# Second-layer aggregation and output product split into four column groups of two heads

## The diff under test

The four pairs of heads become four column groups (`FOURS` = 4) of 32 rows and 96 channels (`FW`). agg is computed as four sets of matmuls with 32 columns of weights each, all into the same 97 columns of one bank, in partitions 32j to 32j+31; the result holds 128x96 instead of 128x384, and the mask keeps one of two heads. One transpose gives 96x128. MT becomes four matmuls with 96 partitions, 32 columns of weights and 384 streamed columns, into the four partition groups of one bank, where it was a sum of three over 128 partitions. The output weights `wp` are stored as 96 partitions by 4 by 384. ScalarE's copy of the transpose goes from 128x384 to 96x128, and VectorE's scaling of agg from 384 to 96 columns. The values and pooled values carry a column of ones in each of the four blocks. The tables of the order of work are as they were.

```diff
-VW = C + 1
+FOURS, FW = 4, C // 4
...
-        wp = sb("wp", [P, KC, C])
+        wp = sb("wp", [FW, FOURS, C])
...
-        vt1 = sb("vt1", [P, 2, VW])
+        vt1 = sb("vt1", [P, 2, FOURS, FW + 1])
...
-        mts, agg = two[:, 0:C], two[:, C:2 * C]
-        crow = agg[0:64, :]
-        aggt = sb("aggt", [P, KC, P])
-        cent = aggt[:, :, 0:64]
+        mts, agg = two[:, 0:C], two[:, C:C + FW]
+        crow = two[0:64, C:2 * C]
+        cent = sb("cent", [P, KC, 64])[:, :, :]
+        aggt = cent[0:FW, 0:2, :].rearrange("p k n -> p (k n)")
...
-        vcx = sb("vcx", [64, VW])
+        vcx = sb("vcx", [64, FOURS, FW + 1])
...
+            def over_heads(out):
+
+                for j in range(FOURS):
+                    last = mm(out[32 * j:32 * j + 32, 0:C], aggt[:, 32 * j:32 * j + 32], wp[:, j, :], start=True, stop=True)
+                return last
...
                         for hf in range(2):
-                            mm(out[:, 0:VW], simm[:, hf * P:hf * P + P], vt1[:, hf, :], start=(hf == 0), stop=False)
-                        last = mm(out[:, 0:VW], sel_q[:, a, :], vcx[:, :], start=False, stop=True)
+                            for j in range(FOURS):
+                                mm(out[32 * j:32 * j + 32, 0:FW + 1], simm[:, hf * P + 32 * j:hf * P + 32 * j + 32], vt1[:, hf, j, :],
+                                   start=(hf == 0), stop=False)
+                        for j in range(FOURS):
+                            last = mm(out[32 * j:32 * j + 32, 0:FW + 1], sel_q[:, a, 32 * j:32 * j + 32], vcx[:, j, :],
+                                      start=False, stop=True)
...
                     elif kind == "aT":
                         pe.wait_ge(freed_dve, win.freed(win.number(("agg", a)))[1])
-                        for k in range(KC):
-                            last = nc.tensor.transpose(out[:, k * P:k * P + P], agg[:, k * P:k * P + P], ident)
+                        last = nc.tensor.transpose(out[0:FW, 0:P], agg, ident)
                     elif kind == "MT":
                         pe.wait_ge(freed_act, win.freed(win.number(("aT", a)))[1])
-                        for k in range(KC):
-                            last = mm(out[:, 0:C], aggt[:, k, :], wp[:, k, :], start=(k == 0), stop=(k == KC - 1))
+                        last = over_heads(out)
...
-                        ins = nc.scalar.activation(aggt[:, :, :].rearrange("p k n -> p (k n)"), out[:, 0:C], ACT.Copy)
+                        ins = nc.scalar.activation(aggt, out[0:FW, 0:P], ACT.Copy)
...
-                        link(v.reciprocal(rs[:, :], out[:, C:VW]))
-                        v.scalar_tensor_tensor(out=agg, in0=out[:, 0:C], scalar=rs[:, :], in1=mask_hm,
+                        link(v.reciprocal(rs[:, :], out[:, FW:FW + 1]))
+                        v.scalar_tensor_tensor(out=agg, in0=out[:, 0:FW], scalar=rs[:, :], in1=mask_hm,
                                                op0=ALU.mult, op1=ALU.mult).then_inc(freed_dve, 1)
```

More of the change, by code:

```diff
@@ L22 @@
 NORM_EPS2 = 1e-24
-VW = C + 1
+FOURS, FW = 4, C // 4
 KROWS = 98
 RING = 4
-C_ID, C_GA, C_BD, C_MD, C_SEL, C_W16, C_ONE, C_NH = 0, 128, 224, 608, 632, 1144, 1176, 1208
-C_COLS = 1209
+C_ID, C_GA, C_BD, C_MD, C_SEL, C_W16, C_ONE, C_NH = 0, 128, 224, 320, 344, 856, 888, 920
+C_COLS = 921
 VECTOR = ("max", "nm", "qk", "gs1", "gs2", "hs1", "hs2", "proj", "cn", "cb", "nrm", "num", "agg", "MT", "outa", "outb", "bw")
@@ L240, in conv_kernel @@
         grp_avg = cst[:, C_GA:C_GA + 96].rearrange("p (k g) -> p k g", k=KC)
-        mask_hm = cst[:, C_BD:C_BD + C]
+        mask_hm = cst[:, C_BD:C_BD + FW]
         mask_d = cst[:, C_MD:C_MD + 24].rearrange("p (k h) -> p k h", k=KC)
@@ L347, in conv_kernel, with fours @@
         LOOPS = (SAMPLES - 2) // 2
+        def fours(ap):
+            return ap.rearrange("p (j c) -> p j c", j=FOURS)
         def quad_view(ap, q):
@@ L388, in _ @@
             sp.dma_start(cst[:, :], consts).then_inc(const_in, 16)
-            for t, src in ((wqkv, qkv_t), (wproj, proj_t), (wf, wf_t), (wv, wv_t), (wp, wp_t)):
+            for t, src in ((wqkv, qkv_t), (wproj, proj_t), (wf, wf_t), (wv, wv_t)):
                 sp.dma_start(t[:, :, :], src.rearrange("(k p) n -> p k n", p=P)).then_inc(const_in, 16)
@@ L393, in _ @@
                     sp.dma_start(t[:, k:k + 1], src[k * P:k * P + P].rearrange("(p o) -> p o", o=1)).then_inc(const_in, 16)
-            sp.dma_start(agg, bv.rearrange("(o c) -> o c", o=1).to_broadcast((P, C))).then_inc(const_in, 16)
+            sp.dma_start(wp[:, :, :], wp_t.rearrange("(j c) n -> c j n", j=FOURS)).then_inc(const_in, 16)
+            for j in range(FOURS):
+                sp.dma_start(agg[32 * j:32 * j + 32, :], bv[FW * j:FW * j + FW].rearrange("(o c) -> o c", o=1)
+                             .to_broadcast((32, FW))).then_inc(const_in, 16)
             sp.dma_start(nalpha, alpha.rearrange("(o c) -> o c", o=1).to_broadcast((P, 1))).then_inc(const_in, 16)
@@ L485, in group_back @@
                 return last
+            def over_heads(out):
+                for j in range(FOURS):
+                    last = mm(out[32 * j:32 * j + 32, 0:C], aggt[:, 32 * j:32 * j + 32], wp[:, j, :], start=True, stop=True)
+                return last
             def max_rows(out):
                 return nc.tensor.transpose(out[0:16, 0:P], nmx[:, :], ident)
-            pe.wait_ge(const_in, 16 * 18)
+            pe.wait_ge(const_in, 16 * 21)
             pe.wait_ge(const_done, 1)
@@ L717, in _ @@
                     act.wait_ge(work_ready, i + 1)
-                    nc.scalar.activation(aggt[:, :, :].rearrange("p k n -> p (k n)"), out[:, 0:C], ACT.Copy).then_inc(freed_act, 1)
+                    nc.scalar.activation(aggt, out[0:FW, 0:P], ACT.Copy).then_inc(freed_act, 1)
                 elif kind == "qk":
@@ L774, in take @@
                     elif kind == "vc":
-                        ins = nc.scalar.activation(vcx[:, 0:C], out[0:64, 0:C], ACT.Copy)
+                        ins = nc.scalar.activation(vcx[:, :, 0:FW], fours(out[0:64, 0:C]), ACT.Copy)
                     elif kind == "cenT":
@@ L787, in take @@
                     elif kind == "v":
-                        ins = nc.scalar.activation(vt1[:, a % 2, 0:C], out[:, 0:C], ACT.Copy)
+                        ins = nc.scalar.activation(vt1[:, a % 2, :, 0:FW], fours(out[:, 0:C]), ACT.Copy)
                     elif kind == "sT":
@@ L937, in _ @@
                 v.memset(ks[96:98, b, :, :].bitcast(f32), 1.0)
-            v.memset(vt1[:, :, C:VW], 1.0)
-            v.memset(vcx[:, C:VW], 1.0)
-            dve.wait_ge(const_in, 16 * 18)
+            v.memset(vt1[:, :, :, FW:FW + 1], 1.0)
+            v.memset(vcx[:, :, FW:FW + 1], 1.0)
+            dve.wait_ge(const_in, 16 * 21)
             link(v.tensor_scalar(cols[:, 9:11], cols[:, 9:11], -1.0, None, ALU.mult))
@@ L1164, in _ @@
         def _(pool):
-            pool.wait_ge(const_in, 16 * 18)
+            pool.wait_ge(const_in, 16 * 21)
             pool.wait_ge(var0_ready, 1)
@@ L1247, in constants @@
     hm = np.arange(P)
-    c[:, C_BD:C_BD + C] = hm[:, None] // CENT == ch[None, :] // DH1
+    c[:, C_BD:C_BD + FW] = hm[:, None] // CENT % 2 == ch[None, :FW] // DH1
     for q in range(QUADS):
```

## The program it belongs to

```python
# layer 1, after v = Wv x + bv and the similarities of 256 tokens n with 16 centres m, per head and quadrant
idx = jnp.argmax(sim, axis=1)
mask = jax.nn.one_hot(idx, sim.shape[1], dtype=sim.dtype).transpose(0, 2, 1)
sim = sim * mask
v2 = v.reshape(b, c, -1).transpose(0, 2, 1)
agg = (jnp.einsum('bmn,bnc->bmc', sim, v2) + vc) / (sim.sum(-1, keepdims=True) + 1.0)
out = jnp.einsum('bmn,bmc->bnc', sim, agg)
...
out = jnp.einsum('bdhw,od->bohw', out, Wp) + bp[None, :, None, None]
```

## Where the time went without the edit

| what | value |
|---|---|
| median of 3 runs | 4961.91 us (4960.56 to 4962.98) |
| the profiled execution's own time | 4961.32 us |
| its span in the trace | 4959.5 us |
| granted TensorE clock, share of full | 0.985 |
| PE busy (matmul) | 4780.1 us, 96% of the span |
| PEld busy (weight load) | 2685.5 us, 54% |
| DVE / ACT / POOL busy | 3297.1 us (66%) / 2434.4 us (49%) / 3512.8 us (71%) |
| chain of waits, by engine | PE 85%, DVE 5%, issue 4%, ACT 3%, POOL 1% |
| chain of waits, lines that the change touches | L650 2%, L638 2% |

### Profiler output for the unedited kernel

The page is one execution under the profiler, slowest core; times in us unless marked ns, Lnnn a source line. Parts: engine busy times, 40 slices in busy tenths (PEclk is TensorE's granted clock), DMA queues, the critical chain, the costliest instruction groups (busy, mean ns, idle before and its releaser), DMA issues.

```text
span 4959.5 us, 84135 instructions
## 1 busy us (share of the span) xinstructions
PE 4780.1 (96%) x22265; PEld 2685.5 (54%) x22265; DVE 3297.1 (66%) x5735; ACT 2434.4 (49%) x4967; POOL 3512.8 (71%) x1556
## 2 busy tenths in 40 slices
PE   7999999999999999999999999999999999999987
PEld 3445555555555555555555555555555555555545
DVE  4767676676766667666676666666676676766753
ACT  1545445454554545445454454544545454454552
POOL 1887777677776777677777677777777676777781
PEclk8999999999999999999999999999999999999998
DMA  3221131211212121122211212112121221222100
GB/s 97 55 71 42 27 84 35 71 36 48 67 32 71 35 75 47 31 66 53 63 45 27 79 41 70 37 46 65 35 71 35 67 53 33 65 49 57 33 26 13
DMA packets 118526, 254.82 MB, mean 51 GB/s; under 512 B 35201, under 2 KB 39937, under 8 KB 118017
## 3 DMA queue, kind: packets, MB, share of 16 engines
q1 hardware_dynamic: 118016, 248.88, 19.3%
HBM read 71.01 MB, written 25.17 MB: 19 GB/s over the span
## 4 chain that ended last, share of the span: by engine, by line
PE 85%; DVE 5%; issue 4%; ACT 3%; SPq 1%; POOL 1%; DMA 0%; ACTq 0%; DVEq 0%; POOLq 0%
PE bank L460 14%; PE bank L678 13%; PE bank L663 13%; PE bank L467 10%; PE bank L473 6%; PE bank L614 5%; PE bank L592 5%; PE bank L620 4%; PE bank L650 2%; DVE mx L920 2%; PE bank L638 2%; PE bank L625 2%; PE bank L570 1%; PE bank L654 1%; PE bank L632 1%
## 5 line engine op out<-in xcount | busy, mean ns | idle before, releaser
L1222 POOL TENSOR_TENSOR psums<-psums,prob 128x1024 f32<-128x1024 f32 x1152 | 2716.6, 2382 | 466.8 <-ACT prob L835 459.0
L920 DVE TENSOR_REDUCE mx<-bank 128x1 f32<-128x512 f32 x3072 | 1983.1, 676 | 679.6 <-PE bank L460 641.5
L835 ACT ACTIVATE prob<-bank 128x512 f32<-128x512 f32 x3072 | 1619.6, 602 | 609.1 <-PE bank L663 545.0
L663 PE MATMUL bank<-qs,ks 98*128 98x512 f32 x3072 | 1374.3, 448 | 35.4 <-ACT prob L835 26.8
L460 PE MATMUL bank<-ks,qs 96*128 96x512 f32 x3072 | 1378.7, 451 | 27.6 <-DVE mx L920 21.4
L1222 POOL TENSOR_TENSOR psums<-prob 128x1024 f32<-128x1024 f32 x192 | 454.1, 2387 | 796.6 <-PE bank L570 713.1
L678 PE MATMUL bank<-prob,vt 128*32 128x512 f32 x6144 | 828.3, 611 | 0.0
L460 PEld LDWEIGHTS bank<-ks,qs 96*128 96x128 f32 x3072 | 590.9, 192 | 399.0 <-issue 141.8
L663 PEld LDWEIGHTS bank<-qs,ks 98*128 98x128 f32 x3072 | 586.3, 191 | 309.0 <-ACT prob L835 103.7
L467 PE MATMUL bank<-xn,wqkv 128*128 128x512 f32 x1152 | 542.4, 608 | 4.6 <-ACT xn L723 3.9
L1106 DVE RECIPROCAL rden<-rden 128x128 f32<-128x128 f32 x384 | 361.3, 942 | 19.9 <-ACT rden L769 19.0
(11 more groups left out here) (116 smaller groups left out, 3808.0 us busy)
## 6 DMA issues: line engine op xcount, KB each, us to landing
ks<-kst SPq DMA_DIRECT2D x576, 128.0 KB, 2.3
qs<-qst SPq DMA_DIRECT2D x1152, 64.0 KB, 2.0
xc<-x SPq DMA_DIRECT2D x75, 512.0 KB, 3.5
xr<-x SPq DMA_DIRECT2D x51, 512.0 KB, 4.5
y<-xr SPq DMA_DIRECT2D x48, 512.0 KB, 3.6
qs<-nmp SPq DMA_DIRECT2D x192, 8.0 KB, 1.8
wqkv<-qkv_t SPq DMA_DIRECT2D x1, 1728.0 KB, 10.1
cst<-consts SPq DMA_DIRECT2D x1, 604.5 KB, 6.3
```

What stands on the lines that cost most here:

```text
L663: mm(score[(4 * S + h) % 3][:, :], ks[0:KROWS, win.ks(g), h, kb * P:kb * P + P], qs[0:KROWS, (2 * g + half) % 3, h, :], start=True, stop=T ...
L835: nc.scalar.activation(prob[:, (2 * S + h // 2) % 6, (h % 2) * 512:(h % 2) * 512 + 512], score[(4 * S + h) % 3][:, :], ACT.Exp, scale=SCAL ...
L920: return v.tensor_reduce(mx[:, half, i, m % 2:m % 2 + 1], out[:, :], AX.X, ALU.max)
L1222: nc.gpsimd.tensor_tensor(psums[:, p, :], so_far, prob[:, (2 * S + p) % 6, :], ALU.add).then_inc(sum_done, 1)
```

## Measured

The kernel now needs 2.7% less time.

| | before | changed |
|---|---|---|
| median | 4962.44 us (4 runs, 4960.56 to 4964.72) | 4823.99 us (4 runs, 4813.66 to 4849.56) |
| ratio to before | | 0.9728, 95% interval 0.969 to 0.9767 |
| span of the profiled execution | 4959.5 us | 4820.2 us |
| granted TensorE clock in it | 0.985 | 0.980 |
| PE busy / PEld busy | 4780.1 / 2685.5 us | 4618.8 / 2584.5 us |

The changed kernel is faster by 138.5 us. TensorE's matmuls lost 161 us of busy time and its weight loads 101 us, ScalarE lost 19 us, VectorE and GpSimd nothing. The runs of the changed kernel also lie further apart than those of before: the shortest, 4813.66 us, had a mean clock of 0.982, the longest, 4849.56 us, one of 0.977.

A forecast was written before the change was run, and what follows sets the result against it. TensorE, busy for 96% of the span, was taken as the bound. Savings of 2.35 us in each of 64 quadrants gave 150 us; less some 16 and about 10 us, 125 us remained: 4837 us, between 4797 and 4882 us.

The forecast's parts named there:

- about 125 us of 150 us arrive: Whole kernel: 2.35 us saved in each of 64 quadrants, 150 us, less some 16 us swallowed and about 10 us of waits.
- The estimate for MT: MT on TensorE: 1.75 us falls to about 0.7 us, and the set ahead gains 0.1 us; 1.15 us saved per quadrant.
- The transposes: TensorE's transposes: two of three go, at 0.17 us each by busy time and less by pitch; 0.2 us saved per quadrant.
- the term that was mis-sized: Agg on TensorE: six passes of 385 columns, about 1.75 us, become 0.6 to 1.0 us; about 1.0 us saved per quadrant.
- The new form itself: Narrow agg on TensorE: six rounds of 97 columns, 24 instructions with their weight loads, 0.6 to 1.0 us in all.
- the 0.08 to 0.15 us a round: Narrow agg on TensorE: assumed time of each of its six rounds, since 24 instructions with weight loads must be issued.
- MT's gain in the first quadrant would be swallowed: Step after MT, once per sample: TensorE already waits there for VectorE's output update, 25.9 us in all; some 16 us lost.
- waits would take 10 us more: TensorE's further waits, place not named: they may grow by about 10 us.

## Looking back

### Why the prediction was right in sum, and where its terms were off

**TensorE's time carries the gain: shown.** The forecast was that matmuls on four column groups run side by side, that TensorE bounds the kernel, and that about 125 us of 150 us arrive, giving 4837 us. Measured were 4823.99 us against 4962.44 us, 138.5 us less. The main cause is TensorE's shorter time in agg and MT: from its start to the second piece behind it, agg fell from 2.67 to 1.09 us and MT from 2.27 to 1.10 us. With agg alone computed at full width again, the kernel took 4929.11 us, 105 us more, of which about 12 us are due to additional instructions on VectorE. With the readers on VectorE and ScalarE made as wide as before (617 and 483 ns instead of 318 and 269 ns), it took 4839.31 us, and its ratio to before (0.9736 to 0.9768) overlaps that of the changed kernel (0.969 to 0.9767): the shorter copies do not carry it. MT at its old width alone was not run; its share is read from the steps of the trace.

**MT and the transposes: about right.** The estimate for MT was 1.15 us in each of 64 quadrants, with 0.1 us of that from the set of weighted values ahead. By the steps (from one set of weighted values to the next) it was 1.29 us in the first quadrant and 0.95 us in the others. There a full-width piece stands directly ahead of MT, and in the second quadrant that piece took 1.39 us where it took 1.29 us: MT gained nothing from its neighbour there, and lost 0.1 us. The transposes saved 0.22 us where 0.2 us was forecast, but almost nothing in the third quadrant.

**Agg: the term that was mis-sized.** The prediction put old agg at 1.75 us, by the passes of MT, and its saving at 1.0 us; it counted the 0.1 us from the set of weighted values ahead for MT alone, and agg has such a set ahead of it too. In the trace of before, agg took 2.33 us to the next piece, and it saved 1.69 to 1.71 us in the second and third quadrant, 1.53 us in the fourth, and 1.15 us in the first, by median steps, together some 6.1 us a sample instead of 4. Its third matmul had 64 partitions among matmuls of 128 and 96: with the same matmul filled up to 128 partitions, streamed columns unchanged, the kernel before fell by 24.9 us, 0.39 us a quadrant. This agrees with what the Trainium skill says in "TensorEngine Tiling (Array Packing)", section Key Properties, that a change of the tiling mode drains TensorE; the 0.39 us would then be the price for there and back, though no run sets the draining apart. The new form itself was estimated well: 0.6 to 1.0 us, measured 0.75 us, though the 0.08 to 0.15 us a round behind it (0.11 us measured) had no row to rest on.

**The loss: larger than forecast, and in another quadrant.** The prediction held that MT's gain in the first quadrant would be swallowed in the next step, where TensorE already waited for VectorE's output update, some 16 us, and that waits would take 10 us more. That step of it failed: the step of the first quadrant's MT gained 1.29 us and the next one lost only 0.09 us. The output update on VectorE stands behind a comparison of two SBUF tiles, and the comparison ended 0.28 us behind an addition of GpSimd's, before the change and after it. Ahead of these additions GpSimd had been idle for 1.42 us in the kernel before, so they came earlier along with TensorE, and the wait in that step hardly grew (1.59 to 1.68 us in the first sample). The losses lay elsewhere, and there were two.

- In the second quadrant's output step (the step behind MT's, with the product with the similarities), which became 0.49 us longer in most samples and 3.7 us longer in 5 of 15 (23.6 us in all). Here GpSimd had been idle for only 0.44 us, MT ahead of it gained 0.95 us, and the additions began 0.49 us later within the step: half of MT's gain was swallowed here, as the prediction had expected it of the first quadrant. The comparison, and the next VectorE instruction behind it, ended behind these additions, and with them the step became longer: in the usual samples it ended 2.75 us behind the second addition, as in the kernel before. In 5 samples the comparison, 0.58 us long before and 1.09 us in the usual case now, took 3.41 us, as it ended only behind the second addition. In those 5 samples TensorE waited 2.45 us for the update, and behind that wait its clock fell to half (1.2 GHz); in the other 10 it did not fall.

  The Trainium skill tells of this meeting in "SBUF — State Buffer", section SBUF: two separate sides: a VectorE instruction with two SBUF inputs and a GpSimd instruction that reads SBUF lock each other out for a whole instruction. The ends of the comparison, 0.28 or 0.29 us behind the end of an addition in all 60 output steps of these two quadrants in both kernels, agree with that.

  With the comparison left out in the second and third quadrant, which gives other clusters, the kernel took 4775.31 us, and TensorE's waits for the output update, 41.4 us, were gone; of these, 25.9 us had been there before the change. The output step still took 7.96 us, against 7.64 us before, 2.76 us behind the end of the second addition, which the next VectorE instruction with two SBUF inputs then met: what makes the usual step longer is GpSimd's lateness, and in the long ones it is the comparison that ends late.
- In the step of the first quadrant's agg, where the clock fell to half in 6 of 15 samples of the profiled run, at 1.7 us each, about 10 us. TensorE was hardly idle ahead of it, but ran narrow and short pieces. Over six traces it fell there in 12 of 45 samples with narrow agg and in none of 45 with the wide one. What in this stretch lowers the clock, and why in some samples only, was not separated further.

So 10.9 us a sample of gain by median steps, 175 us over 16 samples, less about 9 us for the longer output steps, 16 us for the five long ones (3.2 us each above the usual) and 10 us for the clock in agg's step gives 140 us, where the spans differ by 139.3 us. Forecast were 150 us of gain and some 26 us of loss; measured in this way were 175 and 35 us. Agg's saving was sized 33 us too low, that of MT and the transposes 9 us too high, and the loss 9 us too low. That these errors offset each other in part, so that the time came out 13 us from the forecast, is luck.

### What to carry to other kernels

A block-diagonal result from full-width matmuls, most of which a mask throws away, is worth splitting into column groups where TensorE bounds the step: here four groups of 97 columns took 0.75 us where 385 columns took 2.33 us. Price the old form from its own rows, to the second piece behind it, and look for neighbours with another number of partitions. What TensorE gives back moves all that follows against the engines that have not changed: look for the next step in which VectorE and GpSimd read SBUF at once, and at the granted clock of the steps that were changed. Ask how long the unchanged engine had been idle ahead of that step: where GpSimd had 1.42 us of idle time, MT's gain of 1.29 us came through but for 0.09 us, where it had 0.44 us, only half of 0.95 us did.

### What the runs showed of the hardware that was not expected

- A start-to-start time can mislead by 0.18 us: behind a full-width piece of 128 partitions the next matmul is followed after 0.52 us instead of 0.34 us. With agg's third matmul filled up to 128 partitions, agg's time to the next piece fell by 0.58 us, to the second piece by 0.39 us, and the kernel's time by 0.39 us a quadrant.
- A matmul of 64 partitions between matmuls of 128 and of 96 cost 0.39 us more than one of 128 half filled with zeros.
- A VectorE comparison of two SBUF tiles, 0.4 us long where GpSimd was idle, took 0.58 to 5.68 us where it met GpSimd's additions of 2.4 us, and ended 0.28 or 0.29 us behind the end of one of them in 60 of 60 places. Where two additions followed each other directly, it got in between them in some samples and not in others, from the same start to within 0.03 us.
- The granted clock fell to half (from 2525 to 2528.5 us in the sample shown) with no wait on TensorE longer than 0.3 us in the microseconds ahead, behind a stretch of narrow and 8-column matmuls, and six passes of 512 columns took 4.52 us instead of 2.74 us.
- The runs of the changed kernel spread over 36 us (4813.66 to 4849.56 us), and their mean clock went along (0.982 to 0.977); those of before spread over 4 us, and over 9 us in 7 other runs.
